# Two VectorE operations of a leaky scan moved behind the LSTM's h and its low part

**Profile.** One profiled execution on the slowest core, in us unless ns is written; L12 is line 12 of the kernel. 1 busy time (PEld: TensorE's weight loads), 2 busy tenths in 40 slices (PEclk: granted clock), 3 DMA queues, 4 the chain that ended last, 5 costly groups with the idle time before them and its releaser, 6 DMA issues.

```text
span 1377.9 us, 82383 instructions
## 1 busy us (share of the span) xinstructions
PE 1273.8 (92%) x33812; PEld 1170.7 (85%) x33812; DVE 1121.3 (81%) x6480; ACT 705.7 (51%) x3748; POOL 580.1 (42%) x1589
## 2 busy tenths in 40 slices
PE   4799999999999999999999999999999999999974
PEld 3688888989888888888888888888888888988873
DVE  5788888888878888888888888888888888888763
ACT  3545555555555555555555555555555555555543
POOL 3424444444444444444444444444444444444322
PEclk9999999999999999999999999999999999999955
DMA  8000000000000000000000000000000000000000
GB/s 278 6 7 12 11 6 12 11 10 11 12 7 11 11 10 11 12 11 6 12 12 10 12 12 10 8 12 10 12 12 12 6 12 11 6 8 8 8 6 8
DMA packets 34635, 22.67 MB, mean 16 GB/s; under 512 B 19281, under 2 KB 33233, under 8 KB 34257
## 3 DMA queue, kind: packets, MB, share of 16 engines
q1 hardware_dynamic: 33024, 17.31, 4.3%
q10 hardware_dynamic: 1232, 0.10, 0.1%
HBM read 13.20 MB, written 4.19 MB: 13 GB/s over the span
## 4 chain that ended last, share of the span: by engine, by line
PE 43%; DVE 41%; issue 9%; ACT 4%; SPq 1%; DMA 1%; POOL 0%; DVEq 0%; POOLq 0%
PE fo_ps L757 12%; PE ig_ps L757 11%; DVE gate_sums L684 10%; PE tok_ps L757 8%; PE scan_ps L757 7%; PE up_ps L757 6%; DVE moe_sum L601 6%; DVE parts L701 5%; DVE h_both L726 4%; ACT cell_gates L471 3%; DVE gated L712 3%; DVE s_pre L717 2%; DVE x1T L667 2%; DVE hid L616 1%; DVE cell_gates L707 1%
## 5 line engine op out<-in xcount | busy, mean ns | idle before, releaser
L418 POOL TENSOR_TENSOR s_lo<-s_hist,s_hi 128x16 f16<-128x16 f32 x511 | 114.9, 225 | 643.4 <-ACT s_hist L488 643.4
L757 PE MATMUL fo_ps<-h_both,Wh_lo 128*128 128x8 f16 x4096 | 255.0, 168 | 60.5 <-DVE h_both L726 49.6
L757 PEld LDWEIGHTS fo_ps<-h_both,Wh_lo 128*128 128x128 f16 x4096 | 176.0, 96 | 134.1 <-DVE h_both L726 115.9
L471 ACT ACTIVATE cell_gates<-gate_sums 128x48 f32<-128x48 f32 x512 | 124.4, 243 | 290.2 <-DVE gate_sums L684 286.8
L400 POOL TENSOR_TENSOR hid_lo<-hid,hid_hi 128x256 f16<-128x256 f32 x320 | 217.0, 682 | 91.8 <-DVE hid L616 36.1
L757 PE MATMUL fo_ps<-h_both,Wh_hi 128*128 128x16 f16 x4096 | 250.6, 169 | 0.3
L684 DVE TENSOR_REDUCE gate_sums<-fo_ps 128x16 f32<-128x32 f32 x1024 | 189.2, 185 | 74.0 <-PE fo_ps L757 68.2
L480 ACT ACTIVATE cell_gates<-gate_sums 128x16 f32<-128x16 f32 x512 | 110.5, 216 | 175.6 <-DVE gate_sums L684 175.6
L757 PE MATMUL up_ps<-x_hi,W1e_hi 128*128 128x128 f16 x1024 | 192.7, 221 | 3.3 <-DVE hid L616 3.3
L757 PE MATMUL up_ps<-x_lo,W1e_hi 128*128 128x128 f16 x1024 | 192.7, 221 | 0.0
L757 PE MATMUL up_ps<-x_hi,W1e_lo 128*128 128x128 f16 x1024 | 192.6, 221 | 0.0
(11 more groups left out here) (163 smaller groups left out, 4689.7 us busy)
## 6 DMA issues: line engine op xcount, KB each, us to landing
x_in<-x_dram SPq DMA_DIRECT2D x32, 128.0 KB, 2.5
out_dram<-y SPq DMA_DIRECT2D x64, 64.0 KB, 1.9
W1e_sb<-W1e_dram SPq DMA_DIRECT2D x4, 512.0 KB, 9.7
W2e_sb<-W2e_dram SPq DMA_DIRECT2D x4, 512.0 KB, 9.5
w_sb<-w_dram SPq DMA_DIRECT2D x3, 512.0 KB, 8.9
Wx_sb<-Wx_dram SPq DMA_DIRECT2D x1, 1024.0 KB, 8.8
Wh_sb<-Wh_dram SPq DMA_DIRECT2D x1, 1024.0 KB, 10.7
gateW<-L_W_dram SPq DMA_DIRECT2D x2, 256.0 KB, 3.4
```

The source lines that it names most:

```text
L418: pool.tensor_tensor(s_lo[:, (scan + 1) % 2], was, s_hi[:, (scan + 1) % 2], ALU.subtract)\
L471: act.activation(now[:, 0:3 * HB], gate_sums[:, s % 2, 0:3 * HB], ACT.Tanh, scale=0.5 / SCALE)\
L757: return mm(to, w, a, start=start, stop=True, skip_group_check=True)
```

**Starting point.**

| what | value |
|---|---|
| time, median of 3 runs | 1381.62 us (1376.62 to 1382.43) |
| the profiled execution's own time | 1379.71 us |
| its span | 1377.9 us |
| TensorE matmuls busy | 1273.8 us (92%) |
| VectorE busy | 1121.3 us (81%) |
| ScalarE busy | 705.7 us (51%) |
| GpSimd busy | 580.1 us (42%) |
| chain that ended last | TensorE 43%, VectorE 41%, issue 9%, ScalarE 4% |
| `moe_sum` update on VectorE (line 601) | 256 times, 480 ns each |

**Task.**

```python
def lstm_step(carry, xw_t):
    prev_h, prev_c = carry
    A = xw_t + prev_h @ Wh
    i = sigmoid(A[:, 0:H]); f = sigmoid(A[:, H:2*H]); o = sigmoid(A[:, 2*H:3*H])
    g = tanh(A[:, 3*H:4*H])
    next_c = f * prev_c + i * g
    next_h = o * tanh(next_c)
    return ((next_h, next_c), next_h)

def scan_step(h, z_t):
    gate = sigmoid(h @ Wh.T + z_t @ Wz.T + b)
    h_new = tanh(h * leak + gate * z_t)
    return (h_new, h_new)
```

**Change tried.** In each step of VectorE's loop the block with `gated` and `s_pre` stands behind the block that makes h, its fp32 value and its low part, instead of ahead of it. Operands, semaphores and the other engines' programs are the same.

```diff
                 route_step(s)
-                if 0 <= scan < T:
-                    dve.wait_ge(s_sig, scan + 1)
-                    dve.scalar_tensor_tensor(out=gated[:, :, :], in0=s_gate[:, :, :], scalar=1.0,
-                                             in1=z[:, scan // PART % 2, :, scan % PART, :], op0=ALU.add,
-                                             op1=ALU.mult).then_inc(s_gated, 1)
-                    dve.wait_ge(s_gated, scan + 1)
-                    dve.wait_ge(leaked_ready, scan + 1)
-                    dve.scalar_tensor_tensor(out=s_pre[:, :, :], in0=gated[:, :, :], scalar=0.5,
-                                             in1=leaked[:, :, :], op0=ALU.mult, op1=ALU.add).then_inc(s_pre_done, 1)
                 if 0 <= s < T:
                     o = now[:, 4 * HB:5 * HB].rearrange("p (k b) -> p k b", b=B)
...
                         dve.tensor_tensor(h_both[:, (s + 1) % 2, :, 1, :], h_now, h_both[:, (s + 1) % 2, :, 0, :],
                                           ALU.subtract).then_inc(lo_ready, 1)
+                if 0 <= scan < T:
+                    dve.wait_ge(s_sig, scan + 1)
+                    dve.scalar_tensor_tensor(out=gated[:, :, :], in0=s_gate[:, :, :], scalar=1.0,
+                                             in1=z[:, scan // PART % 2, :, scan % PART, :], op0=ALU.add,
+                                             op1=ALU.mult).then_inc(s_gated, 1)
+                    dve.wait_ge(s_gated, scan + 1)
+                    dve.wait_ge(leaked_ready, scan + 1)
+                    dve.scalar_tensor_tensor(out=s_pre[:, :, :], in0=gated[:, :, :], scalar=0.5,
+                                             in1=leaked[:, :, :], op0=ALU.mult, op1=ALU.add).then_inc(s_pre_done, 1)
```

**Predicted.** The 512-step recurrence bounds the kernel, 2.69 us a step, by turns through the h loop and TensorE's work. Losses of 50 us (281 steps) and 10 us (231 steps) gave 1382 + 60 = 1442 us, 8 in 10 between 1402 and 1480.

**Effect.** The kernel now needs 15.4% more time.

The changed kernel takes 1592.1 us (median of 4 runs, 1588.4 to 1595.3), the kernel before in the same comparison 1379.8 us. The ratio is 1.154, with a 95% interval of 1.150 to 1.158: 212 us slower, 0.41 us in each of the 512 steps.

What follows compares the result with a forecast made beforehand.

Steps and rivals of the forecast that it cites:

- Nothing is added, the state only comes later: VectorE, ScalarE: no work added; the scan's second operation starts at 704.41 instead of 703.74, 0.67 us later.
- A later state reaches the loop only through TensorE: TensorE, in program order, stands for the state's low part; o gate's matmuls come later, about 0.15 us reaches next h.
- TensorE would stand about 0.4 us for the state: State's low part ends at 705.24, TensorE wants it at 704.88; the stand is partly taken from its 0.41 us wait.
- those 281 of 512: Steps where TensorE waited for the high part of h, 0.41 us each; net loss 0.18 us each, 50 us.
- the other way that the prediction named: The scan's state has more slack, only the earlier h remains: 1365 us; faster by over 0.5% given 0.08.
- The stand was to reach the next h through the o gate's matmuls: o gate's matmuls come 0.4 us later; VectorE read them some 0.2 us after their end, so about 0.15 us reaches h.
- VectorE's place behind h delays the f gate's sum: In steps with a 0.48 us sum ahead of the f gate's sum, the moved pair delays it by about 0.25 us.
- The other 231 steps: Steps where h has slack: net loss 0.04 us each, 10 us.
- The gain ahead of h: Without the scan's two operations ahead, h begins 0.07 us earlier; in 281 steps at most 20 us.

**Why the prediction was wrong.**

The direction was right; the size was not. Forecast were 1442 us, between 1402 and 1480; measured were 1592.1 us.

The main cause of the 212 us is that the scan's state comes later, and that three engines carry the delay into the loop, not one. The state's two VectorE operations were moved behind h, and the ScalarE operation that makes the state starts 0.81 us behind the start of h on average instead of 0.05 us. With the old VectorE order and only the state made late (0.51 us later), the kernel took 1496.3 us against 1379.1 us. With two more VectorE operations of the pair's size added behind h and the state left early, it took 1431.2 us. With both, and the state 0.81 us later than before, it took 1665.9 us. The changed kernel lacks the pair's time ahead of h, 41 to 44 us by that leg, and its state is 0.05 us earlier than in the last one; it takes 1592.1 us.

Point by point:

- Nothing is added, the state only comes later: right. The state's operation was forecast to start 0.67 us later; it starts 0.68 us later in a step read in both traces, and 0.76 us on average.
- A later state reaches the loop only through TensorE: this is the step that failed, by what it left out. ScalarE and GpSimd run in program order too, and what stands behind the state on them was not followed. On GpSimd the long operation that makes the low part of the expert layer's hidden values (0.67 us, 320 times) slid onto VectorE's first operation on the gates (two inputs in SBUF, `parts` in the kernel), whose mean grew from 226 to 427 ns. The leg of the loop with it grew by 0.24 us a step, more than half of the loss. Cut to 8 of 256 columns, the GpSimd operation gave back 102.8 us in the changed order and 48.1 us in the old one. On ScalarE the two activations of the expert layer slid onto the tanh of f, i and g, which starts 0.145 us behind the sums instead of 0.034 us: 57 us over 512 steps.
- TensorE would stand about 0.4 us for the state: the size was right, the count was not. By the starts of its matmuls it stood 0.39 us, in 398 of 448 steps, in 0 before, and not only in those 281 of 512 in which it had waited for h. So the other way that the prediction named, that the state has more slack and the time falls to 1365 us, is out. The stand was to reach the next h through the o gate's matmuls. They do end 0.48 us later behind h (1.996 against 1.517 us), but VectorE, whose o gate sum stands behind the held operation, waited less for the f and o gates' matmuls than before (43.2 against 68.2 us in all). Another way was left out: TensorE takes up the next h's matmuls 0.353 us behind its start, not 0.250 us, 53 us over 512 steps. That it does so because of the stands is argued from three kernels: it starts at 0.357 us in the one with both costs, where it stood 0.46 us, and at 0.255 and 0.254 us with either cost alone, where it stood 0.18 us and not at all.
- VectorE's place behind h delays the f gate's sum where a 0.48 us sum follows: right. The pair's time there alone cost 52 us; the whole forecast was 60 us, for this and TensorE together.
- The other 231 steps have slack and lose 10 us: wrong. It was read from the 281 waits for h. The changed kernel loses 0.43 us in the mean step, and all sixteen positions of the pattern that repeats every 16 steps are longer (the least by about 0.02 us, the most by about 0.8 us).
- The gain ahead of h, at most 20 us: too small. It was read in one step, in which h began 0.32 us behind the start of tanh of c; the mean over 448 steps was 0.391 us before and 0.310 us after. The leg from the cell's operation to h became 0.086 us shorter, 44 us over 512 steps; against the kernel with both costs and no gain it is 0.080 us shorter, 41 us.

TensorE's clock had a small part. The mean granted clock fell from 0.969 to 0.914 in the profiled run (0.923 to 0.935 in the three others). Windows of the changed kernel (length, busy us of each engine, granted clock, DMA):

```profile
828.50:851.40 22.90, 21.38 (x512) 18.54 (x509) 18.62 (x105) 10.56 (x58) 7.49 (x23) 1.00 0.05 12
851.40:858.30 6.90, 6.82 (x135) 6.46 (x132) 5.17 (x28) 3.09 (x17) 2.09 (x6) 0.51 0.06 13
```

TensorE was busy 21.38 of 22.90 us at the full 2.4 GHz, and then came 6.9 us at half of it, 1.2 GHz. Between the first and the last h there are 38 such stretches with 263 us in all, and 7 with 88 us before. Steps in them, set against steps of the same position out of the 16 at the full clock, are longer by 22 to 26 us in all, by how the edges are counted (1 to 4 us before): about a tenth of the loss.

**What to carry to other kernels.**

When an operation moves later in one engine's program, follow every engine that consumes it, and on each of them what stands behind the consumer in program order: here the costliest leg was that of a GpSimd operation that has nothing to do with the moved data. Where matmuls follow each other closely, read a stand from their starts: the two stands for the scan's state came to 0.39 us in nine of ten steps, and the list of waits showed less than half of it. In this kernel a long GpSimd operation was harmless beside VectorE's sums out of PSUM (0.18 us with or without it) and held a VectorE operation with two SBUF inputs on the loop until its own end (0.63 instead of 0.19 us); an unmoved operation whose mean doubles is the sign of it. Two costs on one loop, measured alone (117 and 52 us), are no sum to forecast from: the kernel with both was 290 us slower, and one of them, the state's delay, was 0.81 us there and 0.51 us alone. How much of the 121 us beyond their sum comes from the later state and how much from slack that both costs need was not separated.

**What the runs showed of the hardware.**

- The GpSimd operation of 128x256 on fp32 data cost 48 us even in the kernel before (1379.1 to 1331.0 us when cut to 8 columns): the VectorE operation that makes the cell had a mean of 232 ns with it and 175 ns without.
- VectorE's first operation on the gates, two inputs of 128x32 in SBUF, took 0.63 us instead of 0.19 us when a 0.67 us GpSimd operation had started 0.08 us ahead of it. In all 298 steps of the changed kernel in which it took over 0.26 us a GpSimd operation had started first, and it ended within 0.08 us of that one's end, while sums out of PSUM beside the same GpSimd operations kept their 0.185 us.
- TensorE's mean granted clock was 0.914 in the changed kernel and 0.903 in the one with both a late state and two more VectorE operations behind h, against 0.969 before, while its busy share of the span in the changed kernel, 91%, was nearly that of before, 92%.
